# A routed two-expert FFN behind a graph layer: when the rows of each tile are asked for

### What is the reference?

```python
def reference(x, adj, gnn_w, gnn_b, Wr, br, ln_g, ln_b, W1, b1, W2, b2):   # names shortened
    x = x + (adj @ (layernorm(x) @ gnn_w) + gnn_b)      # x (16,512,128), adj (16,512,512)
    xt = x.reshape(8192, 128)
    xn = layernorm(xt)
    probs = softmax(xn @ Wr + br)                     
    top_p, top_idx = top_k(probs, 2)                    # 2 of 8 experts for each token
    weights = top_p / top_p.sum(-1)
    y = for every expert e: gelu((norm(xn) * ln_g[e] + ln_b[e]) @ W1[e] + b1[e]) @ W2[e] + b2[e]
    return x + (weights * y[top_idx]).sum()             # W1 (8,128,512), W2 (8,512,128)
```

### What was edited?

SyncE reads the entries of all six early tiles before the first weights, and asks for the rows of all six in a row. Later rows are asked for four tiles ahead, with entries five ahead. The entry of tile 6 is read after the pad stores, and its rows are fetched in the turn of tile 2. The first two tiles of the third stage are fetched together. There is an eighth row buffer. On VectorE `count_lists` stands before the split of tile 1 in place of behind it.

```diff
-    NS = 7
+    NS = 8
...
             sp.wait_ge(first_plan, FIRST)
-            for t in range(2):
+            for t in range(EARLY):
                 of[t] = entries(t)
...
-            load_rows(0)
-            load_rows(1)
-            of[2] = entries(2)
-            load_rows(2)
-            of[3] = entries(3)
+            for t in range(EARLY):
+                load_rows(t)
...
             for t in range(TILES):
 
+                if EARLY < t + 4 < TILES and not VT <= t + 4 <= VT + 1:
+                    fetch(t + 4)
                 if t + 3 < TILES:
-                    if t + 3 != VT:
-                        fetch(t + 3)
                     sp.wait_ge(h_done, HC * (t + 2))
                     load_w(t + 3, w1_dram, w1buf, w1_in)
-                if t + 4 < TILES and t + 4 != EARLY:
-                    of[t + 4] = entries(t + 4)
+                if EARLY < t + 5 < TILES:
+                    of[t + 5] = entries(t + 5)
                 if t + 2 < TILES:
                     sp.wait_ge(y_done, t + 1)
                     load_w(t + 2, w2_dram, w2buf, w2_in)
...
                     for e in range(E - 1):
                         pad_a(e)
+                    of[EARLY] = entries(EARLY)
                 if t + 4 == EARLY:
-                    of[EARLY] = entries(EARLY)
+                    fetch(EARLY)
                 if t + 3 == VT:
                     fetch(VT)
+                    fetch(VT + 1)
...
                 if first == 0:
                     make_rows(UNITS - 1)
+                    count_lists()
                 split_x(first + 1)
-                if first == 0:
-                    count_lists()
```

### Where does the old version spend its time?

The page is one execution under the profiler, slowest core; times in us unless marked ns, Lnnn a source line. Parts: engine busy times, 40 slices in busy tenths (PEclk is TensorE's granted clock), DMA queues, the critical chain, the costliest instruction groups (busy, mean ns, idle before and its releaser), DMA issues. The chain is left out here.

```text
span 468.8 us, 8392 instructions
## 1 busy us (share of the span) xinstructions
PE 404.7 (86%) x2221; PEld 320.6 (68%) x2221; DVE 358.0 (76%) x1254; ACT 267.3 (57%) x517; POOL 225.2 (48%) x232
## 2 busy tenths in 40 slices
PE   3989999999999369859499898996999999899960
PEld 2557677677676347648387787875788888788850
DVE  6658978887868969737459598984899989888960
ACT  3766486485473238817536475662766675676730
POOL 1000245346245373626616455577246777666563
PEclk9999999999999569979979899998999999999995
DMA  7988598898684767787839989987777867878310
GB/s 238 294 285 276 184 340 272 284 345 272 231 322 155 241 220 241 271 268 263 265 101 320 295 259 335 325 263 272 239 273 253 261 220 233 278 242 239 124 39 28
DMA packets 60208, 115.58 MB, mean 247 GB/s; under 512 B 13581, under 2 KB 28639, under 8 KB 60161
## 3 DMA queue, kind: packets, MB, share of 16 engines
q1 hardware_dynamic: 51008, 93.85, 63.4%
q0 software_dynamic: 9152, 21.19, 12.5%
HBM read 91.57 MB, written 37.23 MB: 275 GB/s over the span
## 5 line engine op out<-in xcount | busy, mean ns | idle before, releaser
L1234 DVE TENSOR_TENSOR h_lo<-h,h_hi 128x512 fp32r<-128x512 f32 (+1 forms) x176 | 108.0, 623 | 33.0 <-ACT h_hi L601 30.3
L598 ACT ACTIVATE h<-bank,bbuf 128x512 f32<-128x512 f32 (+1 forms) x176 | 108.3, 628 | 28.8 <-PE bank L756 16.6
L1299 POOL DMA_INDIRECT rows_a<-rows,slot x64 | 63.9, 999 | 114.8 <-DVE rows L1074 90.5
L1312 POOL DMA_INDIRECT rows_b<-xt x76 | 79.8, 1050 | 69.9 <-DVE xt L1239 52.4
L1316 POOL DMA_INDIRECT out_dram<-xt x76 | 79.6, 1048 | 51.2 <-DVE xt L1239 32.1
L610 ACT ACTIVATE yT<-bank,bbuf 128x512 f32<-128x512 f32 (+1 forms) x44 | 27.7, 630 | 86.6 <-PE bank L768 86.6
L754 PE MATMUL bank<-x_hi,w1buf 128*128 128x512 f32 (+1 forms) x176 | 65.8, 374 | 7.8 <-issue 6.2
L766 PE MATMUL bank<-h_hi,w2buf 128*128 128x512 f32 (+1 forms) x176 | 69.6, 395 | 0.0
L767 PE MATMUL bank<-h_lo,w2buf 128*128 128x512 f32 (+1 forms) x176 | 65.7, 374 | 0.0
L768 PE MATMUL bank<-h_hi,w2buf 128*128 128x512 f32 (+1 forms) x176 | 65.7, 373 | 0.0
L756 PE MATMUL bank<-x_hi,w1buf 128*128 128x512 f32 (+1 forms) x176 | 64.7, 367 | 0.0
(11 more groups left out here) (219 smaller groups left out, 659.8 us busy)
## 6 DMA issues: line engine op xcount, KB each, us to landing
w1buf<-w_dram SPq DMA_DIRECT2D x44, 512.0 KB
w2buf<-w_dram SPq DMA_DIRECT2D x44, 512.0 KB
adj_sb<-in_adj_dram SPq DMA_DIRECT2D x16, 1024.0 KB, 6.7
xt<-rows_a SPq DMA_DIRECT2D x16, 520.0 KB, 7.1
xt<-rows_b SPq DMA_DIRECT2D x16, 516.0 KB, 5.5
x_ring<-in_x_dram SPq DMA_DIRECT2D x8, 512.0 KB, 9.3
w_dram<-w1pack SPq DMA_DIRECT2D x8, 512.0 KB, 9.1
w_dram<-w2pack SPq DMA_DIRECT2D x8, 512.0 KB, 10.8
```

The lines of the kernel that those rows point to most:

```text
L598: act.activation(h[:, c, 0:m], psH[c][:, 0:m], ACT.Gelu, bias=bbuf[s][:, c:c + 1]).then_inc(gelu_done, 1)
L1234: V.tensor_tensor(h_lo[p][:, c, 0:m], h[:, c, 0:m], h_hi[p][:, c, 0:m].bitcast(FP32), ALU.subtract).then_inc(h_split, 1)
L1312: G.indirect_dma_start(out=rows_b, out_offset=bass.IndirectOffsetOnAxis(ap=index[:, j, :], axis=0), in_=tile_rows(t)[:, j, 2:WA], in_offse ...
```

### How long did it take before?

| | us |
|---|---|
| median of 3 runs | 467.37 |
| the profiled execution's own time | 470.67 |
| its span in the profile | 468.8 |
| TensorE matmuls busy | 404.7 (86%) |
| VectorE busy | 358.0 (76%) |

### What was predicted before the run?

Where the change acts, TensorE waiting for a tile's rows was taken as the bound. Gains 6.6 + 5.4 + 2.3 + 4 = 18 us, less 6.5 and 3, gave about 8 us: 460 us, range 452 to 469.

### Did it help?

New time over old: 0.9938, so faster.

| us | before | changed |
|---|---|---|
| median of 20 runs | 468.63 | 464.91 |
| ratio, 95% interval | | 0.9938, 0.9912 to 0.9965 |
| the profiled execution's own time | 470.67 | 468.15 |
| its span in the profile | 468.8 | 466.2 |

Executions fall into a faster and a slower state, and the ratio is over the faster ones alone (14 of the changed kernel's 20), so it is not the quotient of the medians: by it the gain is about 2.9 us, by the medians 3.7 us.

The account below looks back on a forecast made before the run.

Parts of the forecast that it names:

- The start: Before tile 0: four more entries at 1.84 us each delay weights and rows by 7.3 us, about 6.5 us on the path.
- Tile 5 and the pad stores: Before tile 5: its row request moves out from behind the table wait and seven pad stores, removing a 6.63 us stall.
- that removes the two later stalls: Tile 9 and a later tile: one more tile of lead brings requests about 5 us forward, removing stalls of 5.40 and 2.34 us.
- the term of the pad stores: Pads now stand before tile 6's rows and tile 5's W1: an estimated 3 us of tile 5's stall moves there.
- The clock: Half-speed matmuls behind each of the two long stalls (tiles 5 and 9): an estimated 2 us apiece, 4 us gained.
- the earlier list counting moves little: On VectorE: the earlier list counting fits in its idle time and moves little; no size given.
- The way to the other side: 7.3 us paid at start, 6.63 us stall whole at tile 6, earlier rows landing slower in a shared queue: about 473 us.

### Why was the prediction right in its direction and wrong in its size?

The forecast was 460 us, about 8 us faster. The kernel became faster, 464.91 us against 468.63 us (ratio 0.9938, 0.9912 to 0.9965), which lies in the range of 452 to 469 us; 3.7 us came of the forecast 8, by the ratio 2.9. There is one profile of the kernel before, of an execution of 470.67 us, and two of the changed kernel, of 468.15 us (the first) and 462.33 us (the second). Tiles 0 to 21 are the second stage; the rows of tiles 0 to 5 are asked for early.

**The main cause of the measured outcome.** The change traded TensorE's waits for rows against a later start and waits for weights. In the second stage the kernel before waited 17.3 us for DMA, all of it rows. The changed kernel waited 18.1 us in the first profile (5.9 rows, 9.1 W1, 3.1 W2) and 14.7 us in the second. With only two entries read before the first weights, and the rest of the change kept, the waits were 10.2 us and the kernel took 456.37 us beside 463.04 us of the changed kernel on one chip (0.9727 against 0.9894 of the kernel before). So the place of the four extra entry reads cost more by the medians (6.7 us) than the whole change brought (4.7 us on that chip); an earlier run of the same edit, on another chip, had 0.9828 of the time before. At tile 0 itself the two traces show 2.9 and 4.3 us of it against the second profile. With the rows asked for three tiles ahead, and the six early requests, the eighth buffer and the earlier list counting kept, the kernel took 1.005 of the time before (1.0007 to 1.0093): the fourth tile of lead is what carries the gain.

**The start.** The prediction charged 6.5 us to the four entries read ahead of the weights: four times 1.84 us, apparently less the 0.79 us that TensorE already waited for tile 0's rows. That wait gave no ground for a deduction: it is no slack, but shows that the rows already set the start of tile 0. The weights went out 5.97 us later (160.20 against 154.23 us), tile 0's wait grew by 5.1 us (0.79 to 5.90) and its turn came 5.3 us later. Right in mechanism, a little too large: an entry took 1.56 us, not 1.84. With two entries first, tile 0 still waited 2.6 to 2.7 us for its rows, so the entries are not all of it; what makes the rest was not tried. The Trainium skill, page "DMA: Bandwidth & Descriptors", section "Latency and other measured facts", gives a floor of about 600 ns for a `tensor_load`, the instruction that reads an entry. The six loads at the start lie above it, 666 ns at least and 672 ns in the median, but of the 38 later loads in the same profile the shortest took 297 ns and the median 451 ns, so the measurement lies under the floor.

**Tile 5 and the pad stores.** The prediction removed the 6.63 us row wait before tile 5 and let an estimated 3 us of it return behind the pad stores. That term was too small: what returned was 4.97 us before tile 5's W1 in the first profile, 3.13 us for W1 and 1.44 us for tile 6's rows in the second. Together with the later start this used up the gain: tile 6 was turned at 216.01 or 213.61 us, against 212.95 us before. With W1 asked for ahead of the pad stores the W1 wait vanished, a 6.37 us wait for the rows of tile 6 came in its place, and the time was 465.92 us, 0.9999 of the kernel before. So that wait is not a request out of place. The kernel asks for tile 6's rows only when the pad stores have landed, and with W1 ahead of them they took up to 8.2 us to land in place of 5.8 to 7.2 us, so that SyncE waited 1.8 us for them: swapping two links of this chain frees nothing. The Trainium skill, same page, section "Queues, rings and completion order", says that each DMA engine takes a queue's descriptors in ring order; the run agrees as far as it shows, since W1 asked for at 197.70 us ahead of the stores was no longer waited for and the stores landed later. A rival stands here: the DMA engines' share was 1.00 from 196 to 204 us before the change, when tile 5's rows were waited for, and 0.97 from 206 to 216 us in the first profile, so the bytes of pads, weights and rows may set this wait whatever their order. No run moved fewer bytes.

**The step that failed: "that removes the two later stalls".** The forecast took 5.4 and 2.3 us off for the fourth tile of lead, and 2 us of half-speed matmuls behind the longer one: 9.7 us between tile 6 and the end of the stage. The row waits did go. But TensorE then waited for weights at nearly the same tiles: 2.67 and 0.44 us for W2 and 4.09 us for W1 in the first profile, 1.81 us for W2 and 1.98 and 0.58 us for W1 in the second. That stretch shrank by 5.1 us (108.93 to 103.79) or 8.4 us (to 100.49). The prediction took the rows, which landed last, for the only load that was late, and never asked when the weights of those tiles landed. How the missing 4 to 5 us divide between this step and the term of the pad stores is not fixed. The first profile falls short of the forecast by 4.6 us here and by 3.4 us between tiles 0 and 6 (2.2 us came of 6.6 + 2 - 3 = 5.6), the second by 1.3 and 0.8 us; but the second is of an execution 2.6 us under the median of 464.91 us, and the profile before of one 2.0 us over its own. The trace shows that the DMA engines' share rose from 0.87 to 0.88 and 0.92 behind tile 6. That bytes begin to bind is a reading of those numbers; no run separated it.

**The clock.** The prediction counted 4 us for matmuls at half speed behind two long waits. Between tiles 6 and 22 TensorE's busy time fell from 96.54 us to 94.47 and 94.08 us at 525 matmuls each, 2.1 to 2.5 us, with a granted clock of 0.98 in place of 0.95. Between tiles 0 and 6 it was 37.09 us before and 37.59 or 35.78 us after, so of the 2 us booked there nothing came in the first profile and 1.3 us in the second. In the first, the matmuls behind the W1 wait again ran at the lower of the two clock levels (granted 0.50 from 210.72 to 216.01 us). The longer wait at the start cost clock too, which the prediction put at nothing: from tile 0's turn to tile 2's TensorE was busy 8.92 us at a clock of 0.74 before, and 9.82 and 10.27 us at 0.67 and 0.64 after.

**Other points.** That the earlier list counting moves little was right: the last write of the table began 19.5 us after tile 0's turn against 20.1 us, and SyncE comes to it later anyhow, behind a wait for TensorE. From tile 22 to the end it took 146.9 us before and 146.4 us in both profiles after, so fetching the first two tiles of the third stage together moved little. The way to the other side that the prediction named (7.3 us at the start paid in full, the 6.63 us wait returning whole at tile 6) came true in part: 5.3 to 5.5 us at the start, 4.6 to 5.0 us before tile 6. What it left out was the gain of the lead behind it. Not tried: the eighth buffer by itself. In the run with three tiles of lead the stretch from tile 6 to 22 was 104.53 us against 108.93 before; whether something besides the lead shortens it, two single profiles do not show.

### What carries over to other kernels?

When a wait for one load is taken away, look up when the other operands of the same instruction land before its full length is booked as gain; here weight waits of 4 to 7 us stood where 9.9 us of row waits had been taken away. In a queue engine's program a register read is not free: four entries at 1.56 us each, moved ahead of the first weights, went with a first tile that came 5 us later, and reading them between the requests again made the kernel 6.7 us faster by the medians. Before a request is moved past another in one queue, look up what waits for the other: here the weights asked for ahead of seven pad stores came in time, the stores landed later, the next rows may only be asked for when they have landed, and the time was 0.9999 of the kernel before.

### What did the runs show of the hardware that was not expected?

- With two entries read first, the rows of tile 0 were asked for 4.2 us earlier (158.45 against 162.69 us), but turned only 2.85 us earlier (168.45 against 171.30): 10.0 us after the issue in place of 8.6 us. The cause is open.
- Behind a wait of 3.13 us the next matmul of 128x512 took 0.50 us and those after it ran at full speed. Behind one of 4.97 us it took 0.79 us and the next ones 0.63 us, against 0.39 us before the wait. The granted clock of the stretch between tiles 0 and 6 was 0.90 in the first case and 0.84 in the second. The length of the wait alone does not decide it: with two entries read first, a wait of 2.49 us was followed by a matmul of 0.80 us and others of 0.63 us, at a granted clock of 0.50.
- In the first profile the shortest of SyncE's register loads from the later table took 0.30 us; the one right behind the seven pad stores took 1.85 to 2.34 us in the profiles of the changed kernel and its variants.
